# Latent attention: latents and queries made transposed, their bf16 parts placed in the stacks by DMA

### What does this kernel compute?

```python
def _L0_attn_b_ref(x, Wq_d, bq_d, W_qk, b_qk, Wkv_d, bkv_d, Wv_u, bv_u, Wo, bo):
    # x is (4, 512, 512); 32 heads, Q_LAT = 12, KV_LAT = 4
    C_q = x @ Wq_d + bq_d
    C_kv = x @ Wkv_d + bkv_d
    q = (C_q @ W_qk + b_qk).reshape(b, s, NUM_HEADS, KV_LAT)
    scores = jnp.einsum('bqhd,bkd->bhqk', q, C_kv) / jnp.sqrt(jnp.asarray(KV_LAT, x.dtype))
    attn = jax.nn.softmax(scores, axis=-1)
    V = (C_kv @ Wv_u + bv_u).reshape(b, s, NUM_HEADS, HEAD_DIM)
    out = jnp.einsum('bhqk,bkhd->bqhd', attn, V).reshape(b, s, NUM_HEADS * HEAD_DIM)
    return out @ Wo + bo
```

### Which lines change?

The 16 key/value latents (four copies of 4, then 16 zero columns to reach partition 32) and the 12 query latents are made with their index on the partitions and all 512 tokens as columns, by four matmuls over the 512 channels; a fifth makes all 128 query rows. Parts are made on whole 128x512 tiles (queries) and 16x512 tiles (keys). Twelve DMAs issued by SyncE place them: three, two and one for the parts of the keys into `kstack`, and as many for the queries into `qM`. VectorE copies `kstack` to the four blocks of `kM` and adds a column that is -1 in the two rows for the maxima. GpSimd clears `qM`, `kM` and `kstack` earlier, ahead of the layer norm. The host reorders and widens the weights. `Q_SLOTS = ((0, 1, 2), (3, 4), (5,))` and `K_SLOTS = ((0, 3, 5), (1, 4), (2,))` existed before. The diff, without the lists of semaphores, the constants and their loads:

```diff
@@ -140,21 +143,20 @@
         self.act = a(23552, 3 * 512).rearrange("p (s n) -> p s n", s=3)
         self.zT = a(25088, 512)
 
-        self.lat = a(22016, NT * 16).rearrange("p (t e) -> p t e", t=NT)
-        self.cqT = a(22080, 512)
-        self.qM = a(22592, NG * S // 2).bitcast(BF16).rearrange("p (h s) -> p h s", h=NG)
-        self.kM = a(32384, 4 * S // 2).bitcast(BF16).rearrange("p (g s) -> p g s", g=GRP)
-        self.tqM = a(24896, H * 16).bitcast(BF16).rearrange("p (h e) -> p h e", h=H)
-        self.tkM = a(25408, NT * 4 * 16).bitcast(BF16).rearrange("p (t r e) -> p t r e", t=NT, r=4)
+        self.qM = a(0, NG * S // 2).bitcast(BF16).rearrange("p (h s) -> p h s", h=NG)
+        self.kM = a(2048, GRP * S // 2).bitcast(BF16).rearrange("p (g s) -> p g s", g=GRP)
+        self.kstack = a(3072, S // 2).bitcast(BF16)
+        self.ckvT = a(22016, 512)
+        self.cqT = a(22528, 512)
+        self.kp = a(23040, 768).bitcast(BF16).rearrange("p (j s) -> p j s", j=3)
+        self.kr = a(23808, 512)
+        self.partsM = a(24320, 768).bitcast(BF16).rearrange("p (j s) -> p j s", j=3)
+        self.rqM = a(25088, 512)
         self.vM = a(25664, NT * 32).rearrange("p (t e) -> p t e", t=NT)
         self.probsM = a(25792, 8 * 512).rearrange("p (s n) -> p s n", s=8)
         self.oM = a(29888, NT * P).rearrange("p (t n) -> p t n", t=NT)
         self.ostM = a(30400, 1024).rearrange("p (s n) -> p s n", s=2)
-        self.rqM = a(31424, 256).rearrange("p (s n) -> p s n", s=2)
-        self.rrM = a(31680, 128)
         self.oMT = a(31808, 512)
-        self.kr = a(32320, NT * LAT).rearrange("p (t e) -> p t e", t=NT)
-        self.kp = a(32336, 3 * NT * LAT // 2).bitcast(BF16).rearrange("p (r t e) -> p r t e", r=3, t=NT)
 
         self.win = a(8192, NC * 2 * DI).rearrange("p (z c n) -> p z c n", z=2, c=NC)
         self.brep = a(8192, 8 * 512).rearrange("p (n s) -> p n s", n=8)
...
@@ -929,107 +932,76 @@
 
 
 def latent_tensor(pe, m, s, a):
-    for t in range(NT):
-        pe.wait_ge(s.ln_copied, NT * (a.i - 1) + t + 1)
-        for c in range(NC):
-            mm = pe.matmul(m.bank[:, 0, 16 * t:16 * t + 16], m.xT[:, c, t * P:(t + 1) * P],
-                           m.wlat[:, c, :], start=(c == 0), stop=(c == NC - 1))
+
+    pe.wait_ge(s.ln_copied, NT * a.i)
+    for c in range(NC):
+        mm = pe.matmul(m.bank[0:NL, 0, :], m.wlat[:, c, :], m.xT[:, c, :], start=(c == 0), stop=(c == NC - 1))
     mm.then_inc(s.lat_made, 1)
+    pe.wait_ge(s.cq_copied, 1)
+    pe.matmul(m.bank[:, 1, :], m.wqk[CQ:NL, :], m.cqT[CQ:NL, :], start=True, stop=True).then_inc(a.projected, 1)
     pe.wait_ge(s.lat_ready, 1)
     for t in range(NT):
-        mm = pe.transpose(m.bank[0:QLAT, 1, t * P:(t + 1) * P], m.lat[:, t, 0:QLAT], m.ident[:, :])
-    mm.then_inc(s.cq_turned, 1)
-    pe.wait_ge(s.cq_copied, 1)
-    for t in range(NT):
-        mm = pe.matmul(m.bank[:, 2, t * P:(t + 1) * P], m.cqT[0:QLAT, t * P:(t + 1) * P], m.wqk[:, :],
-                       start=True, stop=True)
-    mm.then_inc(a.projected, 1)
-    pe.wait_ge(s.klat_stacked, 10)
-    pe.wait_ge(a.consts, 5)
-    for t in range(NT):
-        mm = pe.transpose(m.bankb[:, 1, t * P:(t + 1) * P],
-                          m.tkM[:, t, :, :].rearrange("p r e -> p (r e)"), m.identb[:, :])
-    mm.then_inc(s.klat_turned, 1)
-    for t in range(NT):
-        pe.wait_ge(a.stacked, t + 1)
-        if t >= 2:
-            pe.wait_ge(a.placed_dve, t - 1)
-        for hg in range(NG):
-            mm = pe.transpose(m.bankb[:, 4 + t % 2, hg * P:(hg + 1) * P],
-                              m.tqM[:, GRP * hg:GRP * hg + GRP, :].rearrange("p h e -> p (h e)"),
-                              m.identb[:, :])
-        mm.then_inc(a.turned, 1)
+        mm = pe.transpose(m.bank[:, 2, LAT * t:LAT * t + LAT], m.ckvT[0:LAT, t * P:(t + 1) * P],
+                          m.ident[0:LAT, 0:LAT])
+    mm.then_inc(s.ckv_turned, 1)
 
 
 def latent_vector(dve, m, s, a):
     dve.wait_ge(s.lat_made, 1)
-    dve.tensor_tensor(m.lat, m.bank[:, 0, 0:64].rearrange("p (t e) -> p t e", t=NT),
-                      m.blat[:, :].unsqueeze(1).to_broadcast([P, NT, 16]), ALU.add).then_inc(s.lat_ready, 1)
-    dve.wait_ge(s.lat_ready, 1)
-
-    ckv = m.lat[:, :, QLAT:QLAT + LAT]
-    dve.tensor_copy(m.kp[:, 0], ckv).then_inc(s.klat_stacked, 1)
-    dve.wait_ge(s.klat_stacked, 1)
-    dve.tensor_tensor(m.kr, ckv, m.kp[:, 0], ALU.subtract).then_inc(s.klat_stacked, 1)
-    dve.wait_ge(s.klat_stacked, 2)
-    dve.tensor_copy(m.kp[:, 1], m.kr).then_inc(s.klat_stacked, 1)
-    dve.wait_ge(s.klat_stacked, 3)
-    dve.tensor_tensor(m.kp[:, 2], m.kr, m.kp[:, 1], ALU.subtract).then_inc(s.klat_stacked, 1)
-    dve.wait_ge(s.klat_stacked, 4)
-    for j, part in enumerate((0, 1, 2, 0, 1, 0)):
-        dve.tensor_copy(m.tkM[:, :, :, LAT * j:LAT * j + LAT],
-                        m.kp[:, part].unsqueeze(2).to_broadcast([P, NT, 4, LAT])).then_inc(s.klat_stacked, 1)
-    dve.wait_ge(a.consts, 5)
-    dve.tensor_copy(m.vM[:, :, 0:LAT], ckv).then_inc(s.vlat_made, 1)
-    rr = m.rrM.rearrange("p (h d) -> p h d", d=LAT)
-    for t in range(NT):
-        if t == 0:
-            dve.wait_ge(a.projected, 1)
-        dve.tensor_tensor(m.rqM[:, t % 2, :], m.bank[:, 2, t * P:(t + 1) * P], m.bqk[:, :],
-                          ALU.add).then_inc(a.rotated, 1)
-        dve.wait_ge(a.split1, t + 1)
-        dve.tensor_tensor(rr, m.rqM[:, t % 2, :].rearrange("p (h d) -> p h d", d=LAT),
-                          m.tqM[:, :, 0:LAT], ALU.subtract).then_inc(a.rest, 1)
-        dve.wait_ge(a.split2, t + 1)
-        dve.tensor_tensor(m.tqM[:, :, 5 * LAT:6 * LAT], rr, m.tqM[:, :, 3 * LAT:4 * LAT],
-                          ALU.subtract).then_inc(a.stacked, 1)
-        if t == 0:
-            dve.wait_ge(s.klat_turned, 1)
-            for g in range(GRP):
-                dve.tensor_copy(m.kM[32 * g:32 * g + 32, g, :], m.bankb[32 * g:32 * g + 32, 1, 0:S])\
-                   .then_inc(s.klat_placed, 1)
-        dve.wait_ge(a.turned, t + 1)
-        dve.tensor_copy(m.qM[:, :, t * P:(t + 1) * P],
-                        m.bankb[:, 4 + t % 2, :].rearrange("p (h n) -> p h n", h=NG)).then_inc(a.placed_dve, 1)
+    dve.tensor_scalar(m.ckvT[0:16, :], m.bank[0:16, 0, :], m.blat[0:16, 0:1], None, ALU.add).then_inc(s.lat_ready, 1)
+    dve.wait_ge(s.k_parts[0], 1)
+    dve.tensor_tensor(m.kr[0:16, :], m.ckvT[0:16, :], m.kp[0:16, 0, :], ALU.subtract).then_inc(s.k_left, 1)
+    dve.wait_ge(a.split1, 1)
+    dve.scalar_tensor_tensor(m.rqM, m.bank[:, 1, :], m.bqk[:, 0:1], m.partsM[:, 0, :], ALU.add,
+                             ALU.subtract).then_inc(a.rest, 1)
+    dve.wait_ge(s.k_parts[1], 1)
+    dve.tensor_tensor(m.kp[0:16, 2, :], m.kr[0:16, :], m.kp[0:16, 1, :], ALU.subtract).then_inc(s.k_parts[2], 1)
+    dve.wait_ge(a.split2, 1)
+    dve.tensor_tensor(m.partsM[:, 2, :], m.rqM, m.partsM[:, 1, :], ALU.subtract).then_inc(a.stacked, 1)
+    dve.wait_ge(s.ckv_turned, 1)
+    dve.wait_ge(a.consts, 6)
+    dve.tensor_copy(m.vM[:, :, 0:LAT], m.bank[:, 2, 0:NT * LAT].rearrange("p (t e) -> p t e", t=NT))\
+       .then_inc(s.vlat_made, 1)
+    dve.wait_ge(s.kstack_loaded, 6 * 16)
+    for g in range(GRP):
+        rows = slice(32 * g, 32 * g + 32)
+        dve.tensor_scalar(m.kM[rows, g, :], m.kstack[rows, :], m.minus_col[rows, 0:1], None,
+                          ALU.add).then_inc(s.klat_placed, 1)
 
 
 def latent_scalar(act, m, s, a):
-    act.wait_ge(s.cq_turned, 1)
-    act.activation(m.cqT[0:QLAT, :], m.bank[0:QLAT, 1, :], ACT.Copy).then_inc(s.cq_copied, 1)
-    slots = m.tqM[:, :, 0:24].rearrange("p h (j d) -> p h j d", d=LAT)
-    for t in range(NT):
-        act.wait_ge(a.rotated, t + 1)
-        if t >= 1:
-            act.wait_ge(a.turned, t)
-        src = m.rqM[:, t % 2, :].rearrange("p (h d) -> p h d", d=LAT)
-        act.activation(slots[:, :, 0:3, :], src.unsqueeze(2).to_broadcast([P, H, 3, LAT]),
-                       ACT.Copy).then_inc(a.split1, 1)
-        act.wait_ge(a.rest, t + 1)
-        src = m.rrM.rearrange("p (h d) -> p h d", d=LAT)
-        act.activation(slots[:, :, 3:5, :], src.unsqueeze(2).to_broadcast([P, H, 2, LAT]),
-                       ACT.Copy).then_inc(a.split2, 1)
+    act.wait_ge(s.lat_made, 1)
+    act.activation(m.cqT[CQ:NL, :], m.bank[CQ:NL, 0, :], ACT.Identity, bias=m.blat[CQ:NL, 0:1]).then_inc(s.cq_copied, 1)
+    act.wait_ge(s.lat_ready, 1)
+    act.activation(m.kp[0:16, 0, :], m.ckvT[0:16, :], ACT.Copy).then_inc(s.k_parts[0], 1)
+    act.wait_ge(a.projected, 1)
+    act.activation(m.partsM[:, 0, :], m.bank[:, 1, :], ACT.Identity, bias=m.bqk[:, 0:1]).then_inc(a.split1, 1)
+    act.wait_ge(s.k_left, 1)
+    act.activation(m.kp[0:16, 1, :], m.kr[0:16, :], ACT.Copy).then_inc(s.k_parts[1], 1)
+    act.wait_ge(a.rest, 1)
+    act.activation(m.partsM[:, 1, :], m.rqM, ACT.Copy).then_inc(a.split2, 1)
 
 
 def latent_gpsimd(pool, m, s, a):
 
-
-    pool.wait_ge(s.ln_copied, NT * (a.i - 1) + 1)
```

(70 more changed lines are left out.)

### What does the profiler show before the change?

The page is one execution under the profiler, slowest core; times in us unless marked ns, Lnnn a source line. Parts: engine busy times, 40 slices in busy tenths (PEclk is TensorE's granted clock), DMA queues, the critical chain, the costliest instruction groups (busy, mean ns, idle before and its releaser), DMA issues.

```text
span 3952.8 us, 39262 instructions
## 1 busy us (share of the span) xinstructions
PE 3275.8 (83%) x13944; PEld 1397.9 (35%) x13944; DVE 2498.4 (63%) x3561; ACT 1503.7 (38%) x2583; POOL 1070.3 (27%) x784
## 2 busy tenths in 40 slices
PE   0997897788978976789798778897988777988998
PEld 0443232234432322344323223453233223544444
DVE  7646548975456489755564798554736984554654
ACT  0343535422426254225262542252625421533523
POOL 5001006850010058500101486101013862011010
PEclk6897998998979989989799889897998997989989
DMA  4210001113100011131000110410001104022020
GB/s 130 76 69 1 1 1 43 43 64 89 69 1 1 0 43 43 57 95 69 0 1 0 43 43 16 136 67 3 2 0 43 43 9 110 12 65 62 16 64 12
DMA packets 137354, 162.59 MB, mean 41 GB/s; under 512 B 49862, under 2 KB 96450, under 8 KB 137026
## 3 DMA queue, kind: packets, MB, share of 16 engines
q1 hardware_dynamic: 137154, 159.96, 12.7%
HBM read 109.84 MB, written 11.27 MB: 31 GB/s over the span
## 4 chain that ended last, share of the span: by engine, by line
PE 57%; DVE 23%; issue 7%; ACT 5%; DMA 4%; POOL 3%; SPq 1%; DVEq 0%; ACTq 0%; POOLq 0%; another core or an unknown queue 0%
PE banks L567 7%; PE banks L613 7%; DVE banks L1452 7%; PE banks L596 5%; DVE row_max L660 4%; PE banks L1294 4%; PE banks L1098 4%; PE banks L1232 4%; PE banks L910 3%; PE banks L764 3%; DMA arena<-in_wo 3%; DVE arena L1461 2%; PE banks L1088 2%; PE banks L1146 2%; DVE arena L1452 2%
## 5 line engine op out<-in xcount | busy, mean ns | idle before, releaser
L660 DVE TENSOR_REDUCE row_max<-banks 128x1 f32<-128x512 f32 (+3 forms) x1216 | 761.6, 658 | 246.2 <-PE banks L570 152.6
L725 ACT ACTIVATE arena<-banks 128x512 f32<-128x512 f32 (+1 forms) x1216 | 658.8, 578 | 572.6 <-PE banks L599 362.2
L1294 PE MATMUL banks<-arena,ident 128*128 128x512 f32 x1024 | 543.2, 670 | 187.7 <-POOL arena L1378 112.9
L385 POOL TENSOR_SCALAR ln_rstd<-ln_mean_var 128x1 f32<-128x1 f32 x112 | 42.5, 380 | 2184.3 <-DVE ln_mean_var L341 2184.1
L567 PE MATMUL banks<-arena 128*128 128x512 bf16 (+4 forms) x1536 | 532.6, 371 | 77.2 <-DVE row_max L660 35.2
L1392 POOL TENSOR_TENSOR arena<-arena 128x1024 f32<-128x1024 f32 x172 | 403.8, 2357 | 379.1 <-DMA arena<-state_rows 285.9
L1363 ACT ACTIVATE banks<-arena,A 128x511 f32<-128x511 f32 x512 | 331.7, 681 | 442.0 <-DVE banks L1452 298.2
L596 PE MATMUL banks<-arena 128*128 128x512 bf16 (+4 forms) x1536 | 467.9, 335 | 23.2 <-ACT arena L725 12.3
L1294 PEld LDWEIGHTS banks<-arena,ident 128*128 128x128 f32 x1024 | 208.2, 213 | 515.8 <-issue 214.3
L613 PE MATMUL banks<-arena 128*32 128x512 f32 (+3 forms) x3072 | 327.3, 498 | 1.3
L567 PEld LDWEIGHTS banks<-arena 96*128 96x128 bf16 (+1 forms) x1536 | 155.5, 102 | 466.2 <-DVE row_max L660 359.0
(11 more groups left out here) (192 smaller groups left out, 4371.1 us busy)
## 6 DMA issues: line engine op xcount, KB each, us to landing
arena<-arena SPq DMA_DIRECT2D x288, 128.0 KB
arena<-state_rows SPq DMA_DIRECT2D x64, 512.0 KB, 5.1
arena<-in_W_inT SPq DMA_DIRECT2D x8, 2048.0 KB, 11.7
arena<-in_W_outT SPq DMA_DIRECT2D x4, 2048.0 KB, 11.1
arena<-in_x SPq DMA_DIRECT2D x4, 1024.0 KB, 5.8
arena<-in_wq SPq DMA_DIRECT2D x4, 1024.0 KB, 5.7
arena<-in_wk SPq DMA_DIRECT2D x4, 1024.0 KB, 8.0
arena<-in_wv SPq DMA_DIRECT2D x4, 1024.0 KB, 10.2
```

Of the source, the lines that this page charges most:

```text
L660: dve.tensor_reduce(m.mx[:, hg % 2, v:v + tile.heads], m.bank[:, u % 2, tile.all()].rearrange("p (g n) -> p g n", g=tile.heads), AX.X, ALU ...
L725: act.activation(a.probs[:, i % SLOTS, tile.all()], m.bank[:, 2 + i % 3, tile.all()], ACT.Exp, scale=a.scale).then_inc(a.exped, 1)
L1294: mm = pe.matmul(m.bank[:, 6, :], m.ident[:, :], m.prod(u)[:, x, :], start=False, stop=(k == 3 and x == 1))
```

### What were the times without the change?

| | |
|---|---|
| time, median of 3 | 3950.18 us |
| profiled execution, its own time | 3954.66 us |
| its span | 3952.8 us |
| PE busy | 3275.8 us (83%) |
| DVE busy | 2498.4 us (63%) |
| ACT busy | 1503.7 us (38%) |
| POOL busy | 1070.3 us (27%) |
| mean granted TensorE clock | 0.897 |
| DMA queue q1, share of 16 engines | 12.7% |
| chain that ended last | PE 57%, DVE 23%, issue 7%, ACT 5%, DMA 4%, POOL 3% |

### What did the forecast say?

Bound by a serial preparation, once in each of four first passes; the new chain starts the first score matmul 6.9 us earlier, at about 337.5 us, so four passes save 27 us: 3923 us, range 3911 to 3939.

### What happened to the run time?

New time over old: 0.9922, so faster.

| | before | after |
|---|---|---|
| time, median | 3950.26 us (4 runs, 3949.51 to 3952.94) | 3918.98 us (4 runs, 3918.70 to 3919.83) |
| ratio, 95% interval | | 0.9922 (0.9907 to 0.9936) |
| span of the profiled execution | 3952.8 us | 3917.5 us |

The kernel is 31.3 us faster (3950.26 - 3918.98); 3923 with a range of 3911 to 3939 had been forecast. Measured again later, the unchanged kernels took 3953.0 us (median of 10, 3942.2 to 3963.0) and 3915.3 us (median of 4, 3906.8 to 3923.2), with a ratio of 0.9905 (0.9882 to 0.9927) for the kernel after.

The account below looks back on a forecast made before the run.

Parts of the forecast that it names:

- A microsecond off this path is a microsecond of the pass: Serial preparation before the latent scores: every engine waits for it, so each microsecond taken from it shortens the pass equally.
- the lead of the scores: Latent scores behind the preparation: their lead is bound by VectorE's row maxima and keeps its length.
- Latents no earlier than before: Start of the preparation: four 512-column matmuls behind the last tile's copy take 6.0 us, latents standing at about 324.9 us.
- SyncE is the limit: Placing of the parts: twelve DMAs at 0.60 us each, 0.04 between them, set the pace from 326.3 us.
- the forecast's way to a slower kernel: SyncE's issues stretch to 1.39 us each, passes lose about 2 us each, some 3959 us; slower by over 0.2%: 0.03.
- the tail of the key path: From the last key issue's end, 333.4 us, through landing, block copies and handovers to the first score at about 337.5.
- The landing: Last key DMA: lands about 1.8 us after its issue ends at 333.4 us.
- The four copies to the key blocks: After the last key DMA lands: four copies at 0.42 us each, done at 336.9 us.
- Handovers: Between engines before the first score matmul: they move its start from 336.9 to about 337.5 us.
- the key latents: After the latent matmuls: key latents copied and rounded on VectorE and ScalarE in 1.3 to 1.4 us, until 326.3.
- The clears cost nothing under the feed-forward: GpSimd's clears, moved earlier under the feed-forward, add no time there.

### Why was the prediction right?

The forecast was 27 us saved, 3923 us, and 31.3 us were saved. The main cause: in the kernel before, each of four first passes prepared the latent queries in four token rounds, one after another, while the scores waited. This is one round of the first pass before, from the eight transposes of one token tile (line 958) to those of the next: the copy to the query stack (1002), the bias (988), then the split into parts on ScalarE and VectorE (1015, 991, 1019, 994). Each line has start us, us, engine, written tile, line:

```profile
335.19 1.05 PE banks L958 x8
336.26 0.69 DVE arena L1002
336.95 0.21 DVE arena L988
337.19 0.53 ACT arena L1015
337.74 0.30 DVE arena L991
338.06 0.42 ACT arena L1019
338.51 0.30 DVE arena L994
...
338.86 1.05 PE banks L958 x8
```

The change does that work once on whole tiles and lets DMAs issued by SyncE place it. From the last layer-norm copy to the first latent score it was 25.5 us in the first pass before and 18.1 us after; over four passes and two traces each, 101.05 against 68.8 us, 32.2 us less. With the placing by DMA and whole tiles alone (latents still made token by token and turned) 25.9 us of that were there; with the transposed latents alone, 5.5 us. That the total of 31.3 us lies so near the 32.2 of the preparation is in part chance: all that is not preparation took 3850.9 and 3840.2 us in two traces of the kernel before, and 3848.1 and 3853.2 after.

**A microsecond off this path is a microsecond of the pass.** It held. From the first to the last score matmul of the latent attention it took 107.9 to 108.0 us before and 108.0 to 108.1 us after, in each of the four passes. The earlier start was handed on whole, as the forecast had it of the lead of the scores.

**Latents no earlier than before.** It held. In the first pass the latent matmuls were forecast at 6.0 us and took 6.54; before, the 32 short records ended 6.0 us after the last copy too (318.87 to 324.82). In the second trace they took 5.31 us. Over four passes and two traces each they ended 5.1 to 6.0 us behind the last copy before, 5.7 in the mean, and 5.3 to 6.7 us after, 5.75 in the mean; alone they took 5.6 us in the mean, 0.4 less than forecast. The granted clock goes with their length. These are stretches with the latent matmuls of the kernel after, in passes one and four (length, busy time of each engine with its number of instructions, then the granted clock as a share of 2.4 GHz, DMA share, GB/s):

```profile
312.70:319.30 6.60, 6.53 (x8) 1.39 (x8) 0.01 (x1) 0.01 (x1) 3.48 (x3) 0.55 0.00 0
...
2694.50:2699.90 5.40, 5.18 (x8) 1.17 (x8) 0.16 (x1) 0.16 (x1) 3.49 (x3) 0.70 0.00 0
```

The same eight records took 6.53 us where the granted clock was 0.55, mostly the lower level of 1.2 GHz, and 5.18 us at 0.70. The Trainium skill, page "TensorE: Matmul & The Clock Gate", section "What's actually happening", says of the start of a kernel that how many matmuls it runs at the low clock differs from run to run. The traces show the like in the middle of one, with 6.54 and 5.31 us for the same first pass in two executions.

**SyncE is the limit.** It held, and is shown. Up to the last key DMA eleven issues of 0.57 to 0.61 us, with 0.04 between them, stood on the path; the eleventh was forecast to end 7.1 us after the first began, and 6.95 us were measured (320.77 to 327.72). Issuing each query DMA as two halves, with no byte more, lengthened the preparation by 3.4 us per pass. The longest of the 48 placing issues was 0.62 us, so the forecast's way to a slower kernel, issues stretched to 1.39 us, didn't come about.

**The term that was mis-sized most is the tail of the key path.** The landing was put at 1.8 us behind the end of the last key issue. The page of the profile counts its 1.8 us from the issue on, and so it was here: 1.92 us from the beginning of the issue, 1.3 us behind its end. The Trainium skill, page "DMA: Bandwidth & Descriptors", section "Anatomy of one DMA — SWDGE (gpsimd) path", puts the fixed part of a DMA issued from GpSimd at about 2.0 us. These came from SyncE, and 1.92 us for 16 rows is near it. The four copies to the key blocks were put at 0.42 us each from a line that read PSUM. They took 0.34 from SBUF, 1.5 us in all and not 1.7. Handovers got 0.6 us and needed 0.14 ahead of the first score. Together the first score was forecast 18.6 us behind the last copy and came after 18.1 us in the first pass, and after 17.2, 17.3 and 16.8 us in the others. Of the 1.4 us by which it came earlier in the mean (18.6 less 17.2), about 1.2 are this tail, handovers with it, and 0.4 the latent matmuls (5.6 us in the mean and not 6.0); the key latents took 0.1 longer (1.5 us, 319.26 to 320.77). Hence about 8 us per pass and not 6.9.

**The clears cost nothing under the feed-forward.** Its stage, from its first matmul to the last layer-norm copy, took 191.2 and 189.7 us over four passes in the two traces before and 190.4 and 189.5 us after. In the other four kernels it took 184.5 to 190.2 us: 184.5 with the clears moved (placing by DMA alone) and 184.7 with the clears where they were (transposed latents alone), so no cost of them shows in that scatter. That they were moved mattered: put back behind the bias add, they lengthened the preparation by 2.3 us per pass, because the placing DMAs have to wait for them.

**What stays open.** The medians fell by 31.3 and 37.7 us in the two comparisons, the four preparations by 32.2 us. In the four kernels measured beside a kernel before of 3953.76 us the medians fell by more than the preparations: 16.4 against 5.5 us with the transposed latents alone, 41.1 against 25.9 with the placing alone, 27.3 against 18.8 with the query DMAs in halves, 33.9 against 23.2 with the clears put back. The rest is in stages whose code is the same, and no run takes it apart. The second passes were 695.3 and 696.1 us in the traces before and 698.4 and 701.8 us after, but 694.9 us with the placing alone and 701.6 us with the transposed latents alone. Whether the layout of the program sets a part of that, or only chance, wasn't tried.

### What carries over to other kernels?

Where tiles go one after another through three engines with a handover at each step, and everything else waits, the length of a round is worth more attention than the busy shares of the run: here they stayed at 83% for TensorE and 63% for VectorE, while TensorE's busy time in the preparation fell from 13.7 to 6.9 us per pass and 32 us went with the rounds. DMAs can do the rearranging, but once they are the path, count them: here each cost SyncE about 0.6 us of issue, with 16, 64 or 128 rows alike, so few large ones, in the order in which they are needed, and their targets cleared beforehand. Judge a change of under 1% by the stage it acts on, over all passes and in two traces, since single executions of one kernel differed by up to 21 us (3942.2 to 3963.0), where the change was worth 31.

### What did the runs show of the hardware that was not expected?

An unchanged stage has two lengths. The causal scores took about 79 or about 82 us, with both values in both kernels. The longer one goes with SyncE's DMAs that place the stacks of that stage, ahead of those for its maxima. The DMA queue of SyncE in the kernel before, first pass (start us, us from first to last, number of DMAs):

```profile
144.96 12.23 SPq L832 DMA_DIRECT2D arena<-arena  x14
159.00 1.31 SPq L737 DMA_DIRECT2D arena<-max_rows  x2
```

Fourteen issues took 12.23 us, 0.87 each; where the stage was short, in the third pass of the second trace before, twelve took 7.82 us, 0.65 each. The slow issues are beside a DMA queue that is still moving data when the maxima's DMAs start. Stretches of the first pass, kernel before:

```profile
157.40:162.00 4.60, 3.60 (x14) 0.88 (x12) 3.89 (x8) 0.00 (x0) 0.00 (x0) 0.50 0.44 136
162.00:167.00 5.00, 2.95 (x13) 1.58 (x14) 1.49 (x3) 1.26 (x3) 0.00 (x0) 0.50 0.05 15
167.00:172.00 5.00, 5.00 (x42) 3.08 (x39) 3.78 (x9) 3.00 (x6) 0.00 (x0) 0.75 0.01 3
```

and of the kernel after, the same 10 us and on behind its first score:

```profile
156.40:161.00 4.60, 4.12 (x16) 1.17 (x16) 3.89 (x8) 0.00 (x0) 0.00 (x0) 0.50 0.21 69
161.00:166.00 5.00, 5.00 (x34) 3.19 (x31) 3.33 (x8) 2.88 (x5) 0.00 (x0) 0.60 0.01 3
166.00:171.00 5.00, 5.00 (x51) 2.56 (x48) 3.26 (x7) 2.54 (x5) 0.00 (x0) 1.00 0.01 2
```

Before, the DMA engines are busy at 0.44 in the first stretch against 0.21. PE then has 2.95 busy us of 5 against 5.00, and the granted clock is at 0.75 in the third stretch against 1.00. The second trace of the kernel after shows the same picture in its second pass, with a DMA share of 0.38 and 2.90 busy us. The wait itself is for the DMA of the maxima. In this first pass of the kernel before, the first matmul that needs them started 5.0 us behind that DMA's issue (159.00 to 164.05). In all nine passes with the longer form, of the 32 of the eight traces, TensorE sat idle for 1.4 to 2.9 us just before it, until that DMA had landed; in the 23 shorter ones it did for 0.5 us at most. SyncE took 0.75 to 0.83 us for each of the stack DMAs around the first score matmul in the nine, and 0.65 to 0.74 us in the others. What makes SyncE issue slower in one pass than in another wasn't found.
